# Attention and a mixture of experts: row maxima started from the null score, and new orders of the heads

## What was changed

The reduction of VectorE, which started at a constant (-3e38), starts at the null score of the row, read from SBUF as one value for each partition. The separate maximum `max all`, its tile MM and its semaphore are gone; GpSimd negates MXV itself. The four orders of the main loop are written anew: the same steps of matrix work and copies for each head in another sequence (entries for part 2 that did nothing are dropped, and one scatter slot moves from the third order to the fourth). Loads and null scores of a sequence, and pauses of the row-maximum chain, get other distances. `max_pair` can take another pair of banks, which no order asks for.

```diff
-X_AT = (-24, -18, -5)
-NULL_AT = 21
+X_AT = (-22, -18, -11)
+NULL_AT = 18
...
-NGP = 11
+NGP = 12
...
-ORDER = (("max", 1, 2), ("take y",), ("project qk",), ("slow",), ("scatter",), ("take y",), ("copy v",), ("take y",),
-         ("place",), ("high p",), ("place",), ("high qk",), ("scores", 0), ("low p",), ("scores", 1), ("place",),
-         ("pair", 1), ("max", 0, 1), ("copy qk",), ("max", 1, 1), ("slow",), ("slow",), ("place",), ("values", 3),
-         ("slow",), ("scatter",), ("scores", 2), ("place",), ("values", 0, 1, 2), ("slow",), ("place",),
-         ("project v",))
...
+ORDER = (("take y",), ("take y",), ("scatter",), ("max", 1, 2), ("slow",), ("take y",), ("copy v",), ("high p",),
+         ("scores", 0), ("copy qk",), ("scores", 1), ("place",), ("place",), ("place",), ("high qk",), ("pair", 1),
+         ("max", 0, 1), ("max", 1, 1), ("slow",), ("project v",), ("slow",), ("place",), ("scores", 2),
+         ("values", 0, 1, 2), ("low p",), ("values", 3), ("project qk",), ("place",), ("scatter",), ("slow",),
+         ("place",), ("slow",))
...
     def row_max(u):
-        step("max all", u)
-        mark("mfin", u, by="c_dr")
-        yield
         step("max negate", u)
         mark("ng", u, by="c_ng")
...
-                w.wait_ge(*at("mfin", u - 2))
+                w.wait_ge(*at("ng", u - 2))
+                w.wait_ge(*at("ns", u // 4))
...
+                h = 4 * (u % 4) + ab
                 for pp, q, c0 in tiles:
                     width = 128 * (q + 1)
                     w.wait_ge(s["c_ttr"], n_ttr - 1)
                     e.tensor_tensor_reduce(JUNK[:, n_ttr % 2, 0:width], PS[:, base + ab, c0:c0 + width], M0[:, 512 - width:512],
-                                           1.0, -3e38, ALU.add, ALU.max,
+                                           1.0, NS[:, u // 4 % 2, q, h + 2 * pp:h + 2 * pp + 1], ALU.add, ALU.max,
                                            MXV[:, u % 2, q, 2 * ab + pp:2 * ab + pp + 1]).then_inc(s["c_ttr"], 1)
                     n_ttr += 1
-            elif name == "max all":
-                u, = a
-                for part in range(3):
-                    w.wait_ge(*at("mx", 4 * u + 2, part))
-                    w.wait_ge(*at("mx", 4 * u + 3, part))
-                w.wait_ge(*at("ns", u // 4))
-                e.tensor_tensor(four(MM, u), four(MXV, u), null_of(u), ALU.max).then_inc(s["c_dr"], 1)
...
             elif name == "max negate":
                 u, = a
-                w.wait_ge(*at("mfin", u))
+                for part in range(3):
+                    w.wait_ge(*at("mx", 4 * u + 2, part))
+                    w.wait_ge(*at("mx", 4 * u + 3, part))
                 w.wait_ge(*at("mT", u - 2))
-                e.tensor_scalar(negated(u), MM[:, u % 2, :, :], -1.0, None, ALU.mult).then_inc(s["c_ng"], 1)
+                e.tensor_scalar(negated(u), MXV[:, u % 2, :, :], -1.0, None, ALU.mult).then_inc(s["c_ng"], 1)
```

More of the change, by code:

```diff
@@ new lines @@
+ORDER2 = (("high p",), ("place",), ("project v",), ("place",), ("slow",), ("slow",), ("take y",), ("scores", 1),
+          ("scores", 0), ("slow",), ("pair", 0), ("take y",), ("take y",), ("low p",), ("slow",), ("max", 0, 0),
+          ("place",), ("place",), ("project qk",), ("place",), ("max", 1, 0), ("high qk",), ("scatter",), ("slow",),
+          ("copy v",), ("scores", 2), ("values", 0, 1, 2), ("values", 3), ("place",), ("copy qk",))
+ORDER3 = (("project v",), ("place",), ("slow",), ("slow",), ("take y",), ("high p",), ("scores", 2), ("place",),
+          ("pair", 1), ("take y",), ("scores", 1), ("slow",), ("project qk",), ("place",), ("slow",), ("high qk",),
+          ("scores", 0), ("take y",), ("max", 0, 1), ("max", 1, 1), ("place",), ("values", 0, 1, 2), ("copy qk",),
+          ("low p",), ("scatter",), ("copy v",), ("place",), ("place",), ("values", 3), ("slow",))
@@ new lines @@
+ORDER4 = (("scores", 2), ("pair", 0), ("place",), ("place",), ("scores", 0), ("place",), ("take y",), ("scatter",),
+          ("slow",), ("take y",), ("slow",), ("project qk",), ("take y",), ("slow",), ("max", 0, 0), ("high qk",),
+          ("high p",), ("scatter",), ("low p",), ("slow",), ("project v",), ("copy v",), ("place",), ("place",),
+          ("scores", 1), ("max", 1, 0), ("values", 0, 1, 2), ("place",), ("values", 3), ("pair", 2), ("slow",),
+          ("place",), ("copy qk",), ("max", 0, 2))
@@ L138, in plan @@
         "c_x", "c_pm", "c_am", "c_dm", "c_st", "c_mx", "c_pj", "c_pv", "c_exp", "c_hc", "c_aj", "c_ttr",
-        "c_lp", "c_dj", "c_dv", "c_dr", "c_y", "c_mrow", "c_xr", "c_pg", "c_xts", "c_sc", "c_fill", "c_ph",
+        "c_lp", "c_dj", "c_dv", "c_y", "c_mrow", "c_xr", "c_pg", "c_xts", "c_sc", "c_fill", "c_ph",
         "c_pz", "c_as", "c_dz", "c_nm", "c_sh", "c_na", "c_ng", "c_ps", "c_dl", "c_sc0", "c_lq", "c_k20", "c_k21", "c_k22", "c_ll", "c_xd")}
@@ L222, in proj_qk @@
         step("project qk", u, kind, pp, k, pj_free[k])
+        pj_free[k] = None
         mark("pj", u, kind, pp, by="c_pj")
@@ L271, in plan, with max_pair @@
     mx_free, mx_base = {0: (("wqT", 0),), 1: (("wqT", 1),)}, {}
[L273 to L278, removed]
+    def max_pair(n, part, base):
+        mx_base[n, part] = base
+        store = {0: st_free, 2: mx_free, 5: pj_free}[base]
+        step("max pair", n, part, base, store[0] + store[1])
         mark("mx_pe", n, part, by="c_mx")
+        store[0] = store[1] = None
     def max_bank(n, part):
@@ L284, in max_bank @@
         mark("mx", n, part, by="c_ttr", n=2 if part else 1)
-        (mx_free if base else st_free)[n % 2] = (("mx", n, part),)
+        {0: st_free, 2: mx_free, 5: pj_free}[base][n % 2] = (("mx", n, part),)
     def row_max(u):
-        step("max all", u)
-        mark("mfin", u, by="c_dr")
-        yield
         step("max negate", u)
@@ L718, in plan @@
                 values(ms - 2, args)
-            elif name in ("pair", "max") and args[-1] == 2 and (ms + LM) % 4 < 2:
+            elif name in ("pair", "max") and args[name == "max"] == 2 and (ms + LM) % 4 < 2:
                 continue
             elif name == "pair" and mlive:
-                max_pair((ms + LM) // 2 * 2, *args, ms < 0)
+                part, *base = args
+                max_pair((ms + LM) // 2 * 2, part, *(base or [0 if ms < 0 and len(mx_base) % 2 else 2]))
             elif name == "max" and mlive:
@@ L884, in program @@
     MXV = sb("MXV", [128, 2, 4, 4], F32)
-    MM = sb("MM", [128, 2, 4, 4], F32)
     NG16 = sb("NG16", [128, 2, 80], F16)
```

## What the kernel has to compute

```python
q = (x @ Wq).reshape(Bx, Tx, H, D).transpose(0, 2, 1, 3)      # k, v alike
k = jnp.concatenate([k, jnp.broadcast_to(null_k, (Bx, H, 1, D))], axis=2)
v = jnp.concatenate([v, jnp.broadcast_to(null_v, (Bx, H, 1, D))], axis=2)
att = jnp.einsum('bhtd,bhsd->bhts', q, k) * scale
att = jnp.where(causal, att, jnp.finfo(att.dtype).min)
w = jax.nn.softmax(att, axis=-1)          # subtracts the row maximum, the null score included
y = jnp.einsum('bhts,bhsd->bhtd', w, v)
...
x = _layernorm(x + attention(x))
x = _layernorm(x + experts(x))
```

## The kernel as it stood

| | |
|---|---|
| median of 3 runs | 923.72 us (921.96 to 924.43) |
| the profiled execution's own time | 921.41 us |
| its span in the profile | 919.6 us |
| TensorE matmul busy | 847.6 us (92%) |
| VectorE busy | 680.7 us (74%) |
| ScalarE busy | 629.5 us (68%) |
| GpSimd busy | 677.5 us (74%) |

### One profiled run, no edit

One profiled execution on the slowest core, in us unless ns is written; L12 is line 12 of the kernel. 1 busy time (PEld: TensorE's weight loads), 2 busy tenths in 40 slices (PEclk: granted clock), 3 DMA queues, 4 the chain that ended last, 5 costly groups with the idle time before them and its releaser, 6 DMA issues. The chain is left out here.

```text
span 919.6 us, 25978 instructions
## 1 busy us (share of the span) xinstructions
PE 847.6 (92%) x9488; PEld 624.4 (68%) x9488; DVE 680.7 (74%) x2475; ACT 629.5 (68%) x1190; POOL 677.5 (74%) x607
## 2 busy tenths in 40 slices
PE   5689999999999999999999999988688999999985
PEld 3267777777767777777776777776546777776642
DVE  6677788987988897898798889778654555554437
ACT  3578889898888888889888888878423444443405
POOL 8565566589869968977986996893664777777747
PEclk9899999999999999999999999999889999999988
DMA  5696798845433445434543344400525444444158
GB/s 145 159 294 211 221 259 221 224 112 136 119 89 99 123 103 139 109 80 114 136 119 87 99 112 103 129 32 13 166 76 149 130 121 135 121 129 128 40 187 293
DMA packets 103264, 125.60 MB, mean 137 GB/s; under 512 B 21871, under 2 KB 64446, under 8 KB 102241
## 3 DMA queue, kind: packets, MB, share of 16 engines
q1 hardware_dynamic: 94400, 108.53, 42.9%
q0 software_dynamic: 8736, 15.41, 5.3%
HBM read 32.96 MB, written 41.25 MB: 81 GB/s over the span
## 5 line engine op out<-in xcount | busy, mean ns | idle before, releaser
L2255 POOL TENSOR_TENSOR PL<-PF,PH 128x1280 f16<-128x1280 f32 x121 | 318.0, 2628 | 86.9 <-ACT PH L1588 86.3
L1820 DVE CUSTOM_DVE_ANT_0 JUNK<-PS,M 128x256 f16<-128x256 f32 (+3 forms) x512 | 224.2, 485 | 36.4 <-PE PS L1214 34.8
L1582 ACT ACTIVATE PF<-PS 128x512 f32<-128x512 f32 (+1 forms) x384 | 190.3, 521 | 75.3 <-PE PS L1247 69.2
L2297 POOL DMA_INDIRECT y_rows<-BIG,Q x145 | 140.9, 972 | 54.5 <-issue 33.8
L1588 ACT ACTIVATE PH<-PF 128x1280 f16<-128x1280 f32 x128 | 162.3, 1268 | 4.4 <-PE PS L1266 3.5
L2288 POOL DMA_INDIRECT xe_rows<-PAY,DEST x128 | 130.0, 1015 | 42.8 <-issue 27.7
L1240 PE MATMUL PS<-Q,K 128*128 128x128 f16 (+3 forms) x512 | 152.9, 300 | 2.0 <-ACT PF L1582 2.0
L1264 PE MATMUL PS<-VH,PH 128*128 128x65 f16 x1280 | 137.3, 194 | 11.1 <-DVE Y L1860 5.5
L1265 PE MATMUL PS<-VL,PH 128*128 128x64 f16 x1280 | 137.3, 194 | 0.0
L1266 PE MATMUL PS<-VH,PL 128*128 128x65 f16 x1280 | 137.3, 193 | 0.0
L1264 PEld LDWEIGHTS PS<-VH,PH 128*128 128x128 f16 x1280 | 118.9, 97 | 22.0 <-issue 11.0
(11 more groups left out here) (259 smaller groups left out, 2044.0 us busy)
## 6 DMA issues: line engine op xcount, KB each, us to landing
K<-KH SPq DMA_DIRECT2D x128, 128.0 KB, 2.3
Q<-QH SPq DMA_DIRECT2D x128, 128.0 KB, 2.6
xe_rows<-PAY SPq DMA_DIRECT2D x20, 520.0 KB, 4.1
Q<-xe_rows SPq DMA_DIRECT2D x29, 325.0 KB, 2.9
K<-KL SPq DMA_DIRECT2D x64, 128.0 KB, 2.3
Q<-QL SPq DMA_DIRECT2D x64, 128.0 KB, 2.4
y_rows<-PAY SPq DMA_DIRECT2D x16, 512.0 KB, 4.9
K<-in_L_ffn_w_dram SPq DMA_DIRECT2D x96, 64.0 KB, 2.0
```

Source lines behind the costliest of these rows:

```text
L1582: e.activation(PF[:, n % PBUF, c0:c0 + width], PS[:, k, 0:width], ACT.Exp).then_inc(s["c_exp"], 1)
L1820: e.tensor_tensor_reduce(JUNK[:, n_ttr % 2, 0:width], PS[:, base + ab, c0:c0 + width], M0[:, 512 - width:512], 1.0, -3e38, ALU.add, ALU.ma ...
L2255: e.tensor_tensor(PL[:, n % PBUF, :], PF[:, n % PBUF, :], PH[:, n % PBUF, :], ALU.subtract).then_inc(s["c_lp"], 1)
L2297: e.indirect_dma_start(out=y4[:, :], out_offset=bass.IndirectOffsetOnAxis(ap=XE[:, x_ % 6, k, 128:129].bitcast(I32), axis=0), in_=OUT[:, x ...
```

## Forecast, written ahead of the run

The prediction took TensorE in the heads as the bound and counted only its stalls: half of 10 us visible idle time recovered, 923.7 - 5 = 918.7 us, between 908 and 930; faster 0.56, within 0.3% 0.20, slower 0.24.

## Measured

The kernel now needs 3.8% more time.

The kernel became slower: 956.48 us (953.87 to 961.04) against 921.19 us of the kernel before on the same chips, a ratio of 1.0382 with a 95% interval of 1.0361 to 1.0404.

A forecast was written before the change was run, and what follows sets the result against it.

The forecast's parts named there:

- TensorE sets the pace in the heads: Head stage: TensorE is busy 98.01 and 98.04 us per 100 us, VectorE about 85 us, GpSimd about 84 us.
- Both waits around the maximum go: Dropping the maximum ends its wait for GpSimd and the negation's wait for it; about 23.5 us of VectorE saved.
- The start read from SBUF makes each reduction 59 ns longer: VectorE's 512 reductions read their start from SBUF; a bound of 59 ns each gives 30 us more.
- VectorE's load grows by some 6 us at most, spread out: VectorE: load about even or some 6 us more, spread out instead of lumped in waits of 2 us.
- The new orders only shift who waits: Main loop: the new orders change who waits and leave the work unchanged; no time was set for them.
- Half of 10 us of visible idle time is recovered: TensorE in about 500 us of heads: half of some 10 us visible idle time recovered, 5 us gained.
- The way to the other side: Heads: longer reductions hold score banks and stall TensorE, or wait for GpSimd's port; milder form about 931 us; slower 0.24.

## Afterwards

### Why the prediction was wrong

The prediction said 918.7 us, between 908 and 930, and most likely faster; it measured 956.48 us, 3.8% slower than 921.19 us before.

**The main cause.** The separate maximum was not only a cost. When a sequence is finished, VectorE writes each token's choice of experts as rows of zeros and a one (the one-hots) and sums them to masks, which TensorE multiplies. The maximum stood in VectorE's sequence behind these one-hots and masks, and GpSimd's negation waited for it. That wait kept GpSimd's next subtraction (the low part, 2.6 us on two large operands in SBUF) from starting while VectorE built the one-hots, which also read two operands from SBUF: before the change the one-hots ran at 252.14 to 253.09 us, the negation waited until 254.82 us, and the low part began at 255.06 us. With the maximum gone, the negation runs as soon as the reductions are done, the low part begins among the one-hots, and one of them takes 2.7 us instead of 0.28 us. The mask comes late, and TensorE stands still for 3.5 us and then works at half the clock for some 5 us, once in each of six sequences (20.9 us of waiting in all). This was shown by putting the wait back: with a 0.15 us operation of no use in the maximum's place and GpSimd waiting for it, the kernel took 937.15 us instead of 956.48 us, the waits for the mask fell to 1.1 us, and 16 heads took 78.5 us instead of 81.8 us. An empty slot without operation and wait left it at 954.76 us, on the same chip as the 937.15 us. With a constant start and the new orders, the kernel took 934.45 us with the old maximum and 955.02 us without.

**The rest of the loss**, 13 to 18 us, came with the new orders and distances: with the old maximum and a constant start they took 934.45 us against 921 us, and with the stand-in 937.15 us against 919.40 us of the kernel before on that chip. With the old maximum, the conversion of the indices of the chosen experts took 2.58 us in each of six sequences instead of 0.17 us, as it fell into a pair of low parts, the mask was 1.1 us late each time, and the waits of the negation reached 5.3 us. That these are the 13 us was argued from the trace and not shown by taking them away; orders and distances were not separated either. Nor are the two parts of the loss independent: with the new way of taking the maximum, the old orders took 978.68 us, so there the new orders and distances save 22 us.

**Step by step.**

- *TensorE sets the pace in the heads.* Right, and it stayed so; but it was read from averages over 100 us. In the routing stretches, 20 us in each 77, VectorE was busy 19.8 of 20 us before the change (240 to 260 us, 320 to 340 us), and there a late VectorE operation does stop TensorE.
- *Both waits around the maximum go, 23.5 us of VectorE in all and 10.7 us of GpSimd in 300.* This is the step that failed. The maximum's own waits for the low part went (2.30 us for the longest; the 32 maxima took 20.2 us together), but others took over: the one-hots (879 ns in the mean, 282 before) and the index conversion (2332 ns, 167 before). GpSimd's idle time in front of the negation stayed at 10.7 us in 300. And of the 32 waits, those in the routing stretches were what kept the two engines apart.
- *The start read from SBUF makes each reduction 59 ns longer.* Right to the nanosecond at 128 columns: 285 to 344 ns. With the new orders it was harmless: a constant start under the change gave 955.02 us.
- *VectorE's load grows by some 6 us at most, spread out.* It grew by 35.5 us (680.7 to 716.2 us busy), 24.2 us of them with the read of the start value. Even with the constant start it was 692.0 us, 11.3 us more than before, though the maxima were gone: the blocked one-hots and conversions took their place.
- *The new orders only shift who waits, no price set.* A missing term: 13 us with the old maximum.
- *Half of 10 us of visible idle time is recovered.* The idle time grew: in 120 to 600 us TensorE was busy 449.8 us instead of 468.6 us at a clock of 0.96 instead of 1.00.
- *The way to the other side: longer reductions or a start value that waits for the port, 931 us.* The direction was that of the result, the reason wasn't: the reductions never waited for GpSimd (751 ns for the longest of all 512, at 512 columns). The price missed that a stop of TensorE costs twice, once as a stop and once in the clock.

The two costs of a stop do not simply add up: the stand-in took away 14.4 us of waits for the mask (20.9 to 6.5 us) and some 27 us at half clock (41 to 14 us), and gave back 17.6 to 19.3 us.

The Trainium skill, page "SBUF — State Buffer", section "SBUF: two separate sides", says that GpSimd and VectorE share one port pair as an exclusive lock for a whole instruction, and that a VectorE operation with two SBUF inputs takes it against a GpSimd operation that reads SBUF. The trace agrees: the blocked pair of one-hots ended at 266.04 us, just behind the low part, which ran from 263.25 to 265.90 us. The page "TensorE: Matmul & The Clock Gate" of the Trainium skill, section "HAM oscillation — how this bites in real kernels", says of a kernel whose TensorE waits in every round that the low clock comes back, and is paid for, each time. The granted clock of 0.50 behind each of the six stops of 3.5 us agrees.

**What stays open.** The old orders lose 57 us with the new way of taking the maximum (978.68 us), and the stand-in doesn't give them back (979.46 us). There, every sequence's null scores are six heads earlier, and with the old orders' slots that pushes the step of TensorE that uses the masks from head 45 to head 46 of the loop (as the program lays them out; the earlier null scores alone do it). TensorE then waits 17 us for maxima and 12 us for copies of the values' products in 500 us. Whether moving the null scores alone costs the time was not tried, and the longer reductions are not ruled out there: the constant start was tried with the new orders only, and 320 small copies in the old kernel, which cost 4 us, added 15.4 us to VectorE's busy time, less than the reductions do. A finished sequence's places counted 9 slots later under the change cost 17 us more (973.37 us), which shows how much such positions weigh; it was not taken further.

### What to carry to other kernels

Before you drop an operation that two engines meet at, ask what its wait holds back: list what the waiting engine does next, and what the other is doing at that time, in the stretch where that one is full. A wait of GpSimd that costs nothing may be what keeps it away from an operation of VectorE that it would block, and if so the wait can be kept without the work: a stand-in of 0.15 us gave back 17.6 us here. Count the time at half clock behind a stop of a busy TensorE as a second cost, and read such stretches in windows of 10 to 20 us, not of 100.

### What was new about the hardware

- A one-input conversion of 16 values for each partition from 32-bit integers to fp32 in SBUF waits for GpSimd as operations with two SBUF inputs do: 2.33 us at 257.20 us, in the middle of two low parts that ran from 254.29 to 259.51 us, and 0.17 us when alone. Reciprocals (0.18 us) and reductions with PSUM as first input, SBUF as second and a start value from SBUF (0.34 us at 128 columns) never showed it.
- A start value read from SBUF, one for each partition, adds 55 to 61 ns to the masked reduction whatever its width: 285 to 344, 419 to 474, 551 to 610, 683 to 743 ns at 128, 256, 384 and 512 columns.
- The duration of a short VectorE operation overstates what it occupies: a copy of 0.15 us that began at 303.18 us was followed by the next operation at 303.24 us, and 320 such copies, 48 us in sum, raised VectorE's busy time by 15.4 us and cost the kernel 4 us.
